# One-hots by VectorE, first input products begun a stage earlier, and exponentials transposed by DMAs

## What was changed

1. The bias parts, the scaled identity and the scaled gates of the sparse experts are computed in the feed-forward phase. TensorE lays the biases of the first GRU block and does its products for batches 0 to 2 at the end of that phase (12 matmuls before the last `to_channels`, 24 after it), and those for batch 3 at the start of the GRU phase.
2. VectorE makes the one-hots: four arrays (two pairs) in the feed-forward phase, the other 28 one a step in GRU steps 0 to 27; the reciprocals that it did in steps 0 to 63 come in steps 32 to 95. GpSimd makes values alone. The PSUM banks of the sparse sums and of the candidate gates are exchanged.
3. In the soft MoE the 64 transposes of a batch by TensorE and the 8 PSUM copies of a batch (4 by VectorE, 4 by ScalarE) go, and SyncE issues 64 DMA transposes of 128 x 128 float16 a batch, from SBUF to SBUF, all from one queue. A batch's DMAs wait for its exponentials, and from batch 1 on for the `mix` before. `mix(b, 0)` waits for all 64.

```diff
@@ end of the feed-forward phase, TensorE
             hidden_channels(3, 0)
+            to_channels(1)
             hidden_channels(3, 1)
+            to_channels(2)
             down(3)
-            to_channels(1)
-            to_channels(2)
+            pe.wait_ge(s["first"], 4)
+            pe.wait_ge(s["hact"], 4 * B)
+            pe.wait_ge(s["q2"], 4 * B)
+            pe.wait_ge(s["ch"], 1)
+            pe.wait_ge(s["low"], 1)
+            for _ in gate_biases(k, pe, 0):
+                pass
+            pe.wait_ge(s["ch"], B - 1)
+            pe.wait_ge(s["low"], B - 1)
+            begin = gate_products(k, pe, 0, 0, 0, B - 1)
+            for _ in range(12):
+                next(begin)
             to_channels(3)
+            for _ in begin:
+                pass
@@ feed-forward phase, VectorE
             convolve(0, (1, 2, 3))
+            for h in range(EARLY_HOT):
+                ch.mark(one_hot(k, dve, h))
...
             low_channels(0)
+            low_channels(1)
+            low_channels(2)
             result(3)
-            for b in range(1, B):
-                low_channels(b)
+            low_channels(3)
@@ the GRU, GpSimd
-            for n in range(LEAD):
-                one_hots(n)
-            pool.wait_ge(s["gated"], 4)
...
-                if e == 0 and part == 0:
-                    if n + LEAD < NSC:
-                        one_hots(n + LEAD)
-                    pool.wait_ge(s["hot"], 2 * n + 1)
+                if e == 0 and part == 0 and 2 * n >= EARLY_HOT:
+                    pool.wait_ge(s["hot"], 2 * n + 1 - EARLY_HOT)
@@ the GRU, TensorE
-            pe.wait_ge(s["up"], 1)
-            pe.wait_ge(s["bias"], 6)
-            for _ in inject(0):
+            for _ in gate_products(k, pe, 0, 0, B - 1, B):
                 pass
@@ the GRU, VectorE
-                if t < NSLOT // INV:
-                    piece = k.mu_inv[:, t * INV:(t + 1) * INV]
+                if t < 2 * NSC - EARLY_HOT:
+                    one_hot(k, dve, t + EARLY_HOT).then_inc(s["hot"], 1)
+                if INV_AT <= t < INV_AT + NSLOT // INV:
+                    piece = k.mu_inv[:, (t - INV_AT) * INV:(t - INV_AT + 1) * INV]
                     dve.reciprocal(piece, piece).then_inc(s["inv"], 1)
@@ soft MoE, SyncE
+            for b in range(B):
+                if b:
+                    sp.wait_ge(s["mix"], 2 * b)
+                for q in range(NQ):
+                    sp.wait_ge(s["exp_lo"], NQ * b + q + 1)
+                    for e in range(4 * q, 4 * q + 4):
+                        for part in range(2):
+                            for j in range(2):
+                                sp.dma_start(expl_t[:, part, e, j * P:(j + 1) * P], expl_parts[:, part, j, e * P:(e + 1) * P], transpose=True).then_inc(s["et"], 16)
@@ soft MoE, TensorE
-            def transposes(b, g):
...
-                for part in range(2):
-                    for n in range(4):
-                        t = pe.transpose(out[:, (4 * part + n) * P:(4 * part + n + 1) * P], expl_parts[:, part, j, (4 * q + n) * P:(4 * q + n + 1) * P], k.ident_half[:, :])
-                t.then_inc(s["et"], 1)
...
             def mix(b, q):
                 pe.wait_ge(s["so_dve"], NQ * b + q + 1)
                 if q == 0:
+                    pe.wait_ge(s["et"], 16 * TILES * (b + 1))
@@ soft MoE, ScalarE, before it writes the high part of the next exponentials
-                    act.wait_ge(s["et"], 2 * NQ * b)
+                    act.wait_ge(s["et"], 16 * TILES * b)
@@ soft MoE, VectorE (and the same on ScalarE)
-            def copy_t(b, g):
...
-                dve.tensor_copy(expl_t[:, :, 4 * q:4 * q + 4, j * P:(j + 1) * P], bank[2 + j].bitcast(F16).rearrange("p (a e n) -> p a e n", a=2, e=4)).then_inc(s["et_dve"], 1)
```

More of the change, by code:

```diff
@@ L114, in lasting_tensors @@
     k.x_parts = k.w1[:, :].bitcast(F16).rearrange("p (u c n) -> p u c n", u=2, c=KC)
+    k.bias_parts = k.sb("bias_parts", [P, 2, 8], F16)
+    k.ident_up = k.ident_half
+    k.gated_parts = k.w_ih[:, 0, 0:2 * NSC * E3].rearrange("p (u n e) -> p u n e", u=2, n=NSC)
+    k.gated_up = k.w_ih[:, 0, 2 * NSC * E3:3 * NSC * E3]
+    k.gated_hi = k.w_ih[:, 0, 3 * NSC * E3:4 * NSC * E3].bitcast(F16)[:, 0:NSC * E3]
     k.consts_ready = k.sem("consts_ready")
@@ L563, in _, with one_hot, gate_columns, gate_biases @@
             dve.wait_ge(s_iota, 1)
+R_BANK, Z_BANK, N_BANK, SPARSE_BANK = (0, 1), (6, 7), (4, 5), (2, 3)
+BLK = 16
+GC = KC * B
+PAIRS = ((0, 0), (0, 1), (1, 0))
+EARLY_HOT = 4
+def one_hot(k, eng, h):
+    n, a = h // 2, 1 - h % 2
+    at = k.row_f if a else k.col_f
+    return eng.tensor_scalar(k.hot[:, a, n, :], k.iota_f[:, :], at[:, n:n + 1], None, ALU.is_equal)
+def gate_columns(k, q, m, c):
+    if m < 4:
+        return k.bank[(R_BANK, Z_BANK)[m // 2][q]][:, 0:BLK * GC].rearrange("p (t c b) -> p b t c", c=KC, b=B)[:, :, :, m % 2]
+    return k.bank[N_BANK[q]][:, 0:BLK * GC * 3].rearrange("p (t c b r) -> p b t c r", c=KC, b=B, r=3)[:, :, :, m - 4, 2]
+def gate_biases(k, pe, q):
+    for banks, lo in ((R_BANK, 0), (Z_BANK, 2)):
+        for part in range(2):
+            pe.matmul(k.bank[banks[q]][:, 0:BLK * GC].rearrange("p (t c b) -> p t c b", c=KC, b=B), k.ident_up[:, :],
+                      k.bias_parts[:, part, lo:lo + KC].unsqueeze(1).unsqueeze(3).broadcast_to([P, BLK, KC, B]),
+                      start=(part == 0), stop=False, skip_group_check=True)
+            yield
+    for r, lo in ((1, 6), (2, 4)):
+        for part in range(2):
+            pe.matmul(k.bank[N_BANK[q]][:, 0:BLK * GC * 3].rearrange("p (t c b r) -> p t c b r", c=KC, b=B, r=3)[:, :, :, :, r], k.ident_up[:, :],
+                      k.bias_parts[:, part, lo:lo + KC].unsqueeze(1).unsqueeze(3).broadcast_to([P, BLK, KC, B]),
+                      start=(part == 0 and r == 1), stop=False, skip_group_check=True)
+            yield
+def gate_products(k, pe, q, blk, lo, hi):
+    for m in range(6):
+        for c in range(KC):
+            for u, v in PAIRS:
+                pe.matmul(gate_columns(k, q, m, c)[:, lo:hi], k.w_ih_parts[:, u, c, m * P:(m + 1) * P],
+                          k.x_parts[:, v, c, :].rearrange("p (b t) -> p b t", b=B)[:, lo:hi, blk * BLK:(blk + 1) * BLK],
+                          start=False, stop=False, skip_group_check=True)
+                yield
 def phase_ffns(k, A):
@@ L576, in phase_ffns @@
         warm = sb("ff_warm", [P, 1])
+        bias = sb("bias", [P, 8])
         hid0 = sb("hid0", [P, HP, FC, NTOK], F16)
@@ L589, in phase_ffns @@
         s = {n: k.sem("ff_" + n) for n in
-             "l0_sum gelu0 setup e16 x1 tap cv conv t1x t1c x1tok rnd t2 q1 h hact rnd1 t3 q2 o x2 t4 ch tern tern16 chain".split()}
+             "l0_sum gelu0 setup e16 x1 tap cv conv t1x t1c x1tok rnd t2 q1 h hact rnd1 t3 q2 o x2 t4 ch low first tern tern16 chain".split()}
         block = ctx.enter_context(nc.Block())
@@ L824, in _ @@
             hidden_out(3, 0)
+            channels_out(1)
             hidden_out(3, 1)
-            channels_out(1)
             channels_out(2)
@@ L906, in split @@
                 ch.link(dve.tensor_scalar(parts[:, 0, :, :], src[:, :, :], HSC, None, ALU.mult))
-                ch.mark(dve.scalar_tensor_tensor(parts[:, 1, :, :], src[:, :, :], HSC, parts[:, 0, :, :], ALU.mult, ALU.subtract))
+                dve.scalar_tensor_tensor(parts[:, 1, :, :], src[:, :, :], HSC, parts[:, 0, :, :], ALU.mult, ALU.subtract).then_inc(s["first"], 1)
             def low_channels(b):
                 dve.wait_ge(s["ch"], b + 1)
-                ch.mark(dve.scalar_tensor_tensor(k.x_parts[:, 1, :, b * S:(b + 1) * S], bank[TOK_BANK[b]][:, :].rearrange("p (c n) -> p c n", c=KC), HSC,
-                                                 k.x_parts[:, 0, :, b * S:(b + 1) * S], ALU.mult, ALU.subtract))
+                dve.scalar_tensor_tensor(k.x_parts[:, 1, :, b * S:(b + 1) * S], bank[TOK_BANK[b]][:, :].rearrange("p (c n) -> p c n", c=KC), HSC,
+                                         k.x_parts[:, 0, :, b * S:(b + 1) * S], ALU.mult, ALU.subtract).then_inc(s["low"], 1)
             def ternary(w):
@@ L931, in _ @@
             dve.wait_ge(k.load_gru, 64)
+            dve.tensor_scalar(k.ident_up[:, :], k.ident[:, :], HSC, None, ALU.mult).then_inc(s["first"], 1)
+            ch.mark(dve.tensor_tensor(bias[:, 0:4], k.b_ih[:, 0:4], k.b_hh[:, 0:4], ALU.add))
+            ch.mark(dve.tensor_copy(bias[:, 4:6], k.b_ih[:, 4:6]))
+            ch.link(dve.tensor_copy(bias[:, 6:8], k.b_hh[:, 4:6]))
+            ch.link(dve.tensor_scalar(bias[:, :], bias[:, :], HSC, None, ALU.mult))
+            ch.link(dve.tensor_copy(k.bias_parts[:, 0, :], bias[:, :]))
+            dve.tensor_tensor(k.bias_parts[:, 1, :], bias[:, :], k.bias_parts[:, 0, :], ALU.subtract).then_inc(s["first"], 1)
             split(k.w_ih_parts, k.w_ih)
             split(k.w_hh_parts, k.w_hh)
+            dve.wait_ge(s["first"], 3)
```

(95 more changed lines are left out.)

## The computation

```python
# GRU over 256 steps, state of 4 x 256
gi = x @ W_ih + b_ih
gh = h @ W_hh + b_hh
r = sigmoid(i_r + h_r); z = sigmoid(i_z + h_z); n = tanh(i_n + r * h_n)
h = (1.0 - z) * n + z * h
# soft MoE, for each batch b
logits = einsum('bnd,des->bnes', x_n, mu_n)
dispatch = softmax(logits, axis=1)                     # over the tokens
combine = softmax(logits.reshape(B, N, E * S), axis=-1)  # over the slots
slot_in = einsum('bnd,bnes->besd', x_ln, dispatch)
h = gelu(einsum('besd,edh->besh', slot_in, W1) + b1)
slot_out = einsum('besh,ehd->besd', h, W2) + b2
out = einsum('bsd,bns->bnd', slot_out.reshape(B, E * S, D), combine)
# last layer: 2048 values per expert, placed at (rows, cols) of a 256 x 256 matrix
rows = mask_idx // H; cols = mask_idx % H
xg = xt[:, cols]; contrib = segment_sum((xg * vals).T, rows, num_segments=H)
```

## Where the time went without the edit

| what | value |
|---|---|
| time, median of 3 runs (range) | 917.87 us (913.4 to 919.16) |
| profiled execution: time, span | 913.54 us, 911.6 us |
| TensorE matmul busy | 828.7 us (91%) |
| TensorE weight load busy | 602.4 us (66%) |
| VectorE busy | 547.6 us (60%) |
| ScalarE busy | 388.6 us (43%) |
| GpSimd busy | 208.4 us (23%) |
| granted TensorE clock, mean | 0.74 |
| granted clock, GRU (200 to 600 us) | 0.50 |
| granted clock, soft MoE (700 to 800 us) | 1.00 |

### One profiled run, no edit

One profiled execution on the slowest core, in us unless ns is written; L12 is line 12 of the kernel. 1 busy time (PEld: TensorE's weight loads), 2 busy tenths in 40 slices (PEclk: granted clock), 3 DMA queues, 4 the chain that ended last, 5 costly groups with the idle time before them and its releaser, 6 DMA issues. The chain is left out here.

```text
span 911.6 us, 31782 instructions
## 1 busy us (share of the span) xinstructions
PE 828.7 (91%) x13031; PEld 602.4 (66%) x13031; DVE 547.6 (60%) x2086; ACT 388.6 (43%) x1683; POOL 208.4 (23%) x397
## 2 busy tenths in 40 slices
PE   6677896769999999999999999986699999988998
PEld 4566554647878788887888888763366565766754
DVE  7999879645655444444444444447666656565587
ACT  5777567423333333333333333334445354544411
POOL 1000000395223666422222222236000000000100
PEclk9999899955555555555555555557799999989999
DMA  8600000000000000000000000003000000000000
GB/s 238 227 1 0 1 0 1 14 2 3 4 3 3 4 3 4 3 4 3 3 3 3 3 3 4 3 14 122 0 1 1 2 1 1 1 1 1 1 24 23
DMA packets 10443, 16.74 MB, mean 18 GB/s; under 512 B 2970, under 2 KB 8330, under 8 KB 9867
## 3 DMA queue, kind: packets, MB, share of 16 engines
q1 hardware_dynamic: 10152, 14.91, 5.1%
q10 hardware_dynamic: 162, 0.01, 0.0%
HBM read 13.87 MB, written 1.05 MB: 16 GB/s over the span
## 5 line engine op out<-in xcount | busy, mean ns | idle before, releaser
L1146 PEld LDWEIGHTS psum<-parts,w_hh_parts 128*128 128x128 f16 x8192 | 241.3, 104 | 90.2 <-DVE parts L1271 89.7
L1146 PE MATMUL psum<-parts,w_hh_parts 128*128 128x4 f16 (+1 forms) x8192 | 261.5, 168 | 3.7 <-DVE parts L1271 3.3
L1059 POOL TENSOR_SCALAR values<-hot,gated_parts 128x256 f16<-128x256 f16 x256 | 122.3, 479 | 246.9 <-DVE parts L1275 231.4
L1190 PE MATMUL psum<-values,hot 128*128 128x256 f16 x512 | 170.2, 436 | 7.0 <-POOL values L1059 7.0
L1210 ACT ACTIVATE r_gate<-psum 128x8 f32<-128x8 f32 x256 | 46.3, 181 | 248.9 <-PE psum L1146 248.9
L1268 DVE TENSOR_TENSOR_SCAN n_in<-r_gate,psum 128x24 f32<-128x24 f32 x256 | 52.2, 204 | 141.2 <-ACT r_gate L1210 141.0
L1271 DVE TENSOR_TENSOR_SCAN parts<-k_gate,steps 128x24 f16<-128x24 f32 x256 | 55.3, 216 | 82.4 <-ACT steps L1217 82.4
L1116 PE MATMUL psum<-w,w_ih_parts 128*128 128x64 f16 x576 | 90.2, 321 | 0.0
L1190 PEld LDWEIGHTS psum<-values,hot 128*128 128x128 f16 x512 | 75.6, 181 | 7.1 <-issue 7.1
L362 PE MATMUL psum<-hit,ones_bf 128*128 128x64 bf16 x1024 | 49.0, 200 | 18.0 <-DVE hit L477 17.9
L1215 ACT ACTIVATE k_gate<-psum 128x8 f32<-128x8 f32 x256 | 46.1, 180 | 37.4 <-PE psum L1146 0.2
(11 more groups left out here) (340 smaller groups left out, 1270.5 us busy)
## 6 DMA issues: line engine op xcount, KB each, us to landing
w<-in_w_dram SPq DMA_DIRECT2D x2, 1024.0 KB, 11.2
mu_unit<-in_mu_dram SPq DMA_DIRECT2D x1, 2048.0 KB, 19.0
bw<-in_bw_dram SPq DMA_DIRECT2D x2, 1024.0 KB, 20.3
moe_w<-in_moe_w_dram SPq DMA_DIRECT2D x2, 1024.0 KB, 6.2
x_tok<-in_x_dram SPq DMA_DIRECT2D x4, 256.0 KB, 3.6
x_chan<-in_x_chan_dram SPq DMA_DIRECT2D x1, 1024.0 KB, 8.3
out_dram<-junk SPq DMA_DIRECT2D x8, 128.0 KB, 1.7
w_ih<-in_w_ih_dram SPq DMA_DIRECT2D x1, 768.0 KB, 5.9
```

Of the source, the lines that this page charges most:

```text
L1059: pool.tensor_scalar(values[:, pair % RING, part, :], k.hot[:, 1, n, :], gated_parts[:, part, n, e:e + 1], 0.0, ALU.mult, ALU.add).then_in ...
L1146: return pe.matmul(out, w, state, start=False, stop=last, skip_group_check=True)
L1190: p = pe.matmul(bank[4 + c][:, 0:D], k.hot[:, 0, n, c * P:(c + 1) * P], values[:, pair % RING, part, :], start=(n == 0 and part == 0), sto ...
```

## Measured

Slower: a run takes 19.6% more time than it did.

The changed kernel took 1095.75 us (median of 4 runs, 1092.12 to 1096.93) where the kernel before took 915.63 us (median of 4, 912.43 to 919.16). The ratio is 1.196, with a 95% interval of 1.190 to 1.202: 180 us slower, where 25 us faster was forecast.

A forecast was written before the change was run, and what follows sets the result against it. The prediction took TensorE to set the pace where the change acts: -8 us from part one and 17 us from the soft MoE's transposes made -25 us in total, 893 us, range 882 to 945 us.

The forecast's parts named there:

- The start of the GRU: GRU start: one-hot wait gone, -7 us; first block's products, about -2.5 us; end of feed-forward phase, +1.5 us; sum -8 us.
- TensorE's transposes, 4.2 us a batch: Soft MoE: 64 transposes leave TensorE's path, 4.2 us a batch, 17 us in four batches; PSUM copies mostly hidden.
- The window: Soft MoE, last mix of a batch to the next first mix: some 36 us for 64 DMAs, 0.56 us each.
- The price of one DMA: SyncE's queue in the soft MoE: 0.46 us an issue, as for a plain one, so 29 us for 64, just in time.
- The other side that the prediction had stated: Soft MoE: at 1.1 us a DMA, mix waits 34 us a batch longer, about 1,030 us; slower by over 1%: 0.24.
- the 70 us of that sum: Soft MoE: the time 64 DMA transposes need at 1.1 us each, in the case of about 1,030 us.

## Review

### Why the prediction was wrong

**The cause, stated outright.** A DMA that transposes held the queue of SyncE, which issues it, for 1.23 us (median), almost the same from 16 to 128 KB. The change issues 64 of them a batch from that one queue, while TensorE has other work for only some 33 us. TensorE waits 46 to 51 us in each of the four batches, 198 us together, before the first combining product (`mix`), which needs all 64. With the same data transposed by 16 DMAs of 128 x 512 in place of 64 of 128 x 128, each issue took 1.27 us, the wait was gone and the kernel took 888.4 us in place of 1095.8; with 128 DMAs of 64 x 128 a batch each took 1.23 us and the kernel took 1415.3 us.

**The start of the GRU: right.** The forecast was -7 us for the wait on GpSimd's one-hots, -2.5 us for the first block's products, and +1.5 us at the end of the feed-forward stage, -8 us in all. Traced were -7.2 us from step 0 to the end of the GRU phase, -3.2 us between the start of the phase and step 0, and +1.3 us before it. With these parts of the change alone (one-hots by VectorE, first input products begun a stage earlier) and TensorE's transposes left in, the kernel took 905.6 us, 0.991 of the kernel before.

**TensorE's transposes, 4.2 us a batch: the size came out right, in part by luck.** The forecast took four groups of sixteen at the 1.06 us of their rows. Those rows overlap what follows: before the change the next product came 0.89 us after the start of a group, so four cost 3.6 us. The rest was in a wait for a PSUM copy, and the prediction had called the copies mostly hidden. The kernel before, the product behind the group that starts at 655.24 us, and the waiting group of batch 1:

```profile
656.13 0.38 PE L1519 MATMUL psum<-mu_hi,x_chan 128*128 128x512 f16 x1
...
707.59 1.05 PE L1542 MATMUL psum<-ident_half,hot 128*128 128x128 f16 x16 [0.73 <-DVE mu_unit L2029]
```

3.6 and 0.7 us make the 4.3 us that a batch gained once the DMAs were in time (45.9 us in place of 50.2). The kernel with fewer and larger DMAs was 17.2 us faster than the one without the DMA part (888.4 and 905.6 us).

**The window: too wide, by some 5 us.** The prediction gave 36 us a batch to the DMAs, from the last combining product of one batch to the first of the next in the kernel before. That stretch still held the 64 transposes that the change takes out of it. In the changed kernel the last combining product of batch 0 ended at 738.1 us (row below) and TensorE had run out of other work at 771.4 us (822.52 less the wait of 51.14), 33 us later; and the last DMA must be issued 2.4 us before it is needed, which the prediction left out. By the prediction's own 29 us the DMAs would still have been just in time, so this is not the step that turned the result.

```profile
735.33 2.79 PE L1626 MATMUL psum<-slot_out,mu_unit 128*128 128x256 f16 x24
```

**The price of one DMA: the step that failed.** The prediction took 0.46 us from the issue of a plain load of the kernel before and said that 64 transposes would take 29 us, "just in time". That row was of another kind of DMA. Measured was 1.23 us for an issue, and 83 us for the 64 of batch 1, with the gaps between them and a few longer issues: 54 us more than forecast. From 738.2 us, when the queue could begin, to the last landing at 822.5 us are 84.4 us, less 33 us of other work: the 51.1 us that TensorE waited there. Even as plain copies the same 64 would not have made it: they took 0.60 us each to issue, 0.67 us in a row, 43 us for 64, and the kernel took 928.6 us. The prediction named a limit for being in time, 0.56 us each (with the window as traced and the landing it is about 0.48 us), and no row of the kernel before showed a price for a DMA from SBUF to SBUF, transposing or not. A range with its top at 945 us, and a chance of 0.66 for a faster kernel, rested on a number that nothing had shown. The other side that the prediction had stated came closest: at 1.1 us each, about 1,030 us.

**What it left out.** While TensorE waits, its granted clock falls. In batch 0 it was 0.55 in the wait, 0.65 under the first 48 combining products and 1.00 (2.4 GHz) in the 8 us behind them; 0.50 is the lower level of 1.2 GHz. Those 48 products then took some 8 us in place of 5.4, about 10 us in four batches. That is the smaller part of what lies between the "about 1,030" and the measured time: the 83 us for 64 DMAs in place of the 70 us of that sum make some 50 us in four batches. In the kernel with 16 DMAs a batch the first 48 products take 5.40 us again.

The Trainium skill, Advanced Engine Details and Errata, section X-Bar Transpose (TRN2), says that transpose DMAs are as fast as regular ones on this chip. By that rule the 64 would take the 43 us of the plain copies, and the time would be 929 us. For the issue of a 32 KB block the trace does not agree: 1.23 us against 0.60 us, and the measurement decides. The Trainium skill, DMA: Bandwidth & Descriptors, section Rules for kernel authors, says to merge many small transfers into a large one, as one under 64 KB is mostly overhead. The trace agrees, and in the transposes of this kernel it held above 64 KB too: blocks of 16, 32 and 128 KB held the queue for 1.23, 1.23 and 1.27 us.

### What to carry to other kernels

Moving work from a busy engine to DMAs is paid by the number of DMAs times the time that one issue holds its queue, against the time until the first use; count that product, and the landing of the last one, before anything else, and take the price of the same kind of DMA, not of the nearest row. When a wait names a DMA, look at two numbers: a landing time that stays the same through a long run of DMAs (2.4 us here), together with DMA engines busy for a tenth of the time, points to the issuing queue as the limit. The cure shown here is fewer, larger DMAs; whether a second issuing queue would have helped no run tried. When two changes come together, time each alone: here one gave 8 us, and the other would have given 17 us with a quarter of the DMAs and took 190 us as it was written.

### What the runs showed of the hardware

- The issue of a DMA transpose of float16 from SBUF to SBUF held SyncE's queue for a median of 1.23 us (64 x 128), 1.23 us (128 x 128) and 1.27 us (128 x 512): eight times the data for 3% more. A plain copy of the 128 x 128 block held it for 0.60 us. What the queue does in that time no run here shows, nor from what size on it would grow. In a row, with the gaps between them, the transposes of 128 x 128 came every 1.30 us and the plain copies every 0.67 us.
- The data moved are not the limit: the 16 DMA engines were busy for 11 to 12 us a batch on average, whether 64 or 16 DMAs carried them.
- TensorE's granted clock was 0.55 over a wait of 49 us, 0.65 in the 8 us of matmuls behind it and 1.00 in the next 8 us; the first 48 matmuls of 128 x 256 took 8.25 us where they take 5.40 us at 1.00.
- Sixteen transposes of 128 x 128 float16 on TensorE have a row of 1.06 us, but the next product starts 0.89 us after their start.
- A one-hot of 128 x 256 took VectorE 0.35 us where GpSimd had taken 0.92 us, and the GRU's steps did not get longer by it: from step 0 to the end of the phase 423.7 us, where 430.9 us before, less the wait of 7.0 us that went, make 423.9 us.
